# A decoder layer with a selective state-space scan: scan steps of eight states of one sequence, products summed by accumulating transposes, gate in token layout

### What does this kernel compute?

```python
# state-space block, D_IN = 1024, N = 16 states, K = 4 taps, R = 32
proj = x @ W_in.T;  u, gate = proj[..., :1024], proj[..., 1024:]
u = silu(conv_b + causal depthwise convolution of u with 4 taps)
ts, Bm, Cm = split(u @ W_x.T, [32, 16, 16]);  each divided by its root mean square
dt = softplus(ts @ W_dt.T + b_dt);  A = -exp(A_log)
state = state * exp(dt_t * A) + (dt_t * u_t) * B_t      # over 64 tokens, per channel and state
y_t = sum over states of state * C_t
y = (y + u * D) * silu(gate);  x = layernorm(x + y @ W_out.T)
# cross-attention, 8 heads of 64: softmax of keys over positions, of queries over the head
context = softmax(Wk @ ctx) @ (Wv @ ctx).T;  out = Wo @ (context applied to softmax(Wq @ x)) + bo
x = layernorm(x + out / |out| * g * 8)
# feed-forward, FF = 1792, weights in {-1, 0, 1} with scales
x = layernorm(x + (silu(x @ gate_w.T) * (x @ up_w.T)) @ down_w.T)
```

### What does the change do?

- A unit takes 8 states of one sequence (still 512 elements, still 32 units), so that a drive is two matmuls of 512 columns in place of four of 256.
- The halves of a product are no longer added: TensorE transposes each state's product and accumulates the transposes in PSUM, together with x * D. This gives y by token; the gate is projected by token, so one VectorE operation multiplies with it; TensorE transposes the result back and ScalarE copies it for the output projection.
- The gate's projection moves from the stage ahead of the scan into it.
- The 64 rows of ts, B, C are made by channel; squares and roots are ScalarE's, the means a matmul. C goes to DRAM and comes back broadcast to all partitions.
- dt's bias is a row of the matmul, softplus is exp, log and one VectorE operation (min and max); dt * x is made by GpSimd for 6 of 8 chunks, and split after the transposes.
- The residual x is added by transposes accumulated into the output's PSUM bank. All keys are finished inside the scan steps. Small inputs come in one packed load, gw is loaded after unit 8, uw and dw as before.

The core of the diff:

```diff
-DRING, SRING, PRING, QRING = 4, 4, 6, 4
-POOL_EVERY, POOL_LAST = 2, 28
-ADD_LAG, LAG = 3, 4
-GATED_LAG, OUT_LAG = 1, 2
+DRING, SRING, PRING, QRING = 3, 4, 3, 4
+DRIVES = 3
+SUM_LAG, GATED_LAG, BACK_LAG, COPY_LAG, OUT_LAG = 2, 3, 6, 7, 8
+DT_GROUPS = [(0, 2), (2, 4), (4, 8)]
 WARM = 5
 LN_EPS, RMS_EPS = 1e-5, 1e-6
...
 
...
 
             load("xt", xt[:, :, :], x_t)
             for p in range(PAIRS):
-                load(f"win{p}", win[:, :, 256 * p:256 * p + 256], w_in[p])
+                load(f"win{p}", win[:, p, :, :], w_x_half[p])
             load("wx", wx[:, :, :], w_x)
-            sp.wait_ge(wdt_zero, 1)
-            load("wdt", wdt[0:RK, :], w_dt)
-            for p in range(PAIRS, 2 * PAIRS):
-                load(f"win{p}", win[:, :, 256 * p:256 * p + 256], w_in[p])
+            load("wdt", wdt[0:RK + 1, :], w_dt)
...
-            for j in range(BC):
-                load(f"ctx_t{j}", ctx1[j][:, :, 0:64], ctx_t[j])
+            load("wo", wo_sb[:, :, :], wo)
+            sp.wait_ge(bcn_done, 1)
+            for b in range(BC):
+                sp.dma_start(c_mem[:, b, :], bcn[RK + NS:64, b, 0, :]).then_inc(c_stored, 16)
+            sp.wait_ge(c_stored, 16 * BC)
+            for g in range(NG):
+                load(f"c{g}", c_all[:, g * GS:(g + 1) * GS, :, :], c_mem[g * GS:(g + 1) * GS].partition_broadcast(P))
             load("wout", wout[:, :, :], w_out)
-            load("x_res", x1[:, :], x_tok)
-            load("us", us_sb[:, :], up_s)
-            for r in range(2):
-                load("bo", bo_sb[64 * r:64 * r + 64, :], bo)
-                load("gain", g8[64 * r:64 * r + 64, :], gain)
-
-            sp.wait_ge(gate_full, 2)
-            for r in range(2):
...
-                load("wk", wk_raw[64 * r:64 * r + 64, :], wk)
-            for j in range(BC):
-                for r in range(2):
-                    load(f"ctx{j}", c2[j][64 * r:64 * r + 64, :], ctx[j])
...
+            def x_times_d(p):
+                pair = slice(2 * p, 2 * p + 2)
+                pool.wait_ge(xs_done, p + 1)
+                pool.tensor_tensor(xd[:, pair, :], xs[:, pair, :],
+                                   dsk[:, pair].unsqueeze(2).to_broadcast([P, 2, P]), ALU.mult).then_inc(xd_done, 1)
+
+            need(pool, "const")
+            for p in range(PAIRS):
+                x_times_d(p)
+            pool.wait_ge(neg_exp, 1)
+            pool.tensor_scalar(neg_a[:, :, :], neg_a[:, :, :], -1.0, 0.0, ALU.mult, ALU.add).then_inc(neg_done, 1)
...
+            def diagonals(b, g):
                 pool.wait_ge(b_lo_done, 1)
+                states = slice(g * GS, (g + 1) * GS)
...
-                ins.then_inc(diag_done, 1)
-
-            for g in range(NG - 1):
-                diagonals(g)
...
+            def dt_times_x(d):
+
+                pool.wait_ge(dt_done, dt_group(d) + 1)
+                pool.wait_ge(du_t_full, d - 1)
+                pool.tensor_tensor(
+                    du[:, d % 2, :, :, :],
+                    dt[:, d, :].rearrange("p (b l) -> p b l", b=BC).unsqueeze(2).to_broadcast([P, BC, 2, L]),
+                    xs[:, d, :].rearrange("p (b l) -> p b l", b=BC).unsqueeze(2).to_broadcast([P, BC, 2, L]),
+                    ALU.mult).then_inc(du_done, 1)
 
             def products(u):
-
+                d, g, b = unit(u)
                 pool.wait_ge(scan_done, u + 1)
-                if u < NG:
-                    pool.wait_ge(cbc_done, u + 1)
-                if u >= PRING:
-                    pool.wait_ge(prod_used, u - PRING + 1)
-                g = u % NG
-                pool.tensor_tensor(prod[:, u % PRING, :, :], state[:, u % SRING, :, :],
-                                   c_all[:, g * GN:(g + 1) * GN, :], ALU.mult).then_inc(prod_done, 1)
-
-            def add_products(u):
-
-                pool.wait_ge(prod_done, u + 1)
-                to = prod[:, u % PRING, 0:GN // 2, :]
-                pool.tensor_tensor(to, to, prod[:, u % PRING, GN // 2:GN, :], ALU.add).then_inc(half_pool, 1)
+                if u < CHUNK:
+                    need(pool, f"c{g}")
+                if u >= BC * PRING:
+                    pool.wait_ge(sum_done, u // BC - PRING + 1)
+                pool.tensor_tensor(prod[:, u // BC % PRING, :, b, :], state[:, u % SRING, :, :],
+                                   c_all[:, g * GS:(g + 1) * GS, b, :], ALU.mult).then_inc(prod_done, 1)
...
+
+                    pool.wait_ge(proj_full, PAIRS)
+                    load_ffn("gw", gw, gate_w)
+
+            pool.wait_ge(att_full, len(ATT))
             load_ffn("uw", uw, up_w)
 
...
-            act.activation(rms[:, 1:3], rms[:, 1:3], ACT.Ln, bias=eps_rms[:, :], scale=1.0 / NS).then_inc(rms_log, 1)
+            act.wait_ge(ssm_full, 1)
+            act.activation(sq[0:64, :], ssm_ps[0:64, 0:P], ACT.Square).then_inc(sq_done, 1)
+            act.activation(neg_a[:, :, :], at["a"].rearrange("p (d n) -> p d n", d=DC), ACT.Exp).then_inc(neg_exp, 1)
+            act.wait_ge(mean_full, 1)
+            act.activation(rms[0:64, :], ssm_ps[0:64, P:2 * P], ACT.Ln, bias=eps_rms[0:64, :]).then_inc(rms_log, 1)
...
+            def softplus(k):
+
+                lo, hi = DT_GROUPS[k]
+                part = dt[:, lo:hi, :].rearrange("p c t -> p (c t)")
+                act.wait_ge(dt_full, k + 1)
+                act.activation(part, dt_ps[k][:, 0:P * (hi - lo)], ACT.Exp).then_inc(dt_exp, 1)
+                act.wait_ge(dt_exp, k + 1)
+                act.activation(part, part, ACT.Ln, bias=1.0).then_inc(dt_log, 1)
+
+            def du_high(d):
+                act.wait_ge(du_t_full, d + 1)
+                if d >= 4:
+
+                    act.wait_ge(drive_full, CHUNK * (d - 3))
+                act.activation(du_t[:, d % 4, :, :], prep_ps[:, 2 * P:4 * P].rearrange("p (b d) -> p b d", b=BC),
+                               ACT.Copy).then_inc(du_hi, 1)
+
+            def decays(q, half):
+                d, g = q // NG, q % NG
+                if half == 0:
+                    if q >= DRING:
+                        act.wait_ge(scan_done, BC * (q - DRING + 1))
+                    if g == 0:
+                        act.wait_ge(dt_done, dt_group(d) + 1)
+                for n in range(GS // 2 * half, GS // 2 * (half + 1)):
                     ins = act.activation(
-                        decay[:, u % DRING, n, :, 1:L],
+                        decay[:, q % DRING, :, n, 1:L],
                         dt[:, d, :].rearrange("p (b l) -> p b l", b=BC)[:, :, 1:L],
-                        ACT.Exp, scale=neg_a[:, d, g * GN + n:g * GN + n + 1])
+                        ACT.Exp, scale=neg_a[:, d, g * GS + n:g * GS + n + 1])
                 ins.then_inc(decay_done, 1)
 
...
+            def copy_y(d):
+                act.wait_ge(yb_full, d + 1)
+                if d >= 2:
+                    act.wait_ge(out_done, d - 1)
+                act.activation(y[:, d % 2, :], prep_ps[:, 0:P], ACT.Copy).then_inc(y_done, 1)
...
-            held = ssm_out
-            dve.tensor_scalar(tsn[:, :], held[:, 0:RK], rms[:, 0:1], None, ALU.mult).then_inc(tsn_done, 1)
...
+            dve.tensor_tensor(tst[0:RK, :], ssm_ps[0:RK, 0:P], rms[0:RK, :], ALU.mult).then_inc(tst_done, 1)
+
+            def both(x):
+                return x.rearrange("p (b l) -> p b l", b=BC).unsqueeze(2).to_broadcast([RK, BC, 2, L])
+
+            dve.tensor_tensor(bcn[RK:64, :, :, :], both(ssm_ps[RK:64, 0:P]), both(rms[RK:64, :]),
+                              ALU.mult).then_inc(bcn_done, 1)
+            dve.wait_ge(b_full, 1)
+            held_b = ssm_ps[:, 2 * P:2 * P + BC * NS].rearrange("p (b n) -> p b n", b=BC)
+            dve.tensor_copy(b_hi[:, :, :].bitcast(F32R), held_b).then_inc(b_hi_done, 1)
+            dve.wait_ge(b_hi_done, 1)
+            dve.tensor_tensor(b_lo[:, :, :], held_b, b_hi[:, :, :], ALU.subtract).then_inc(b_lo_done, 1)
+
...
+            def softplus(k):
+
+                lo, hi = DT_GROUPS[k]
+                part = dt[:, lo:hi, :].rearrange("p c t -> p (c t)")
+                dve.wait_ge(dt_log, k + 1)
+                dve.scalar_tensor_tensor(out=part, in0=part, scalar=LN_MOST, in1=dt_ps[k][:, 0:P * (hi - lo)],
+                                         op0=ALU.min, op1=ALU.max).then_inc(dt_done, 1)
+
+            def dt_times_x(d):
+                dve.wait_ge(dt_done, 1)
                 dve.tensor_tensor(
-                    diag_c[:, g * GN:(g + 1) * GN, :], ident[:, :].unsqueeze(1).to_broadcast([P, GN, P]),
-                    c_nrm[:, g * GN:(g + 1) * GN].unsqueeze(2).to_broadcast([P, GN, P]),
-                    ALU.mult).then_inc(diag_c_done, 1)
-
...
+            def du_low(d):
+
+                dve.wait_ge(du_hi, d + 1)
+                part = du_t[64:P, d % 4, :, :]
+                dve.tensor_tensor(part, prep_ps[64:P, 2 * P:4 * P].rearrange("p (b d) -> p b d", b=BC),
+                                  part.bitcast(F32), ALU.subtract).then_inc(du_t_done, 1)
+
...
             def scan(u):
```

(176 more changed lines are left out.)

561 lines of the change are left out of this document (218 added, 343 removed).

### What does the profiler show before the change?

One profiled execution on the slowest core, in us unless ns is written; L12 is line 12 of the kernel. 1 busy time (PEld: TensorE's weight loads), 2 busy tenths in 40 slices (PEclk: granted clock), 3 DMA queues, 4 the chain that ended last, 5 costly groups with the idle time before them and its releaser, 6 DMA issues.

```text
span 189.3 us, 3093 instructions; the slowest of 8 cores (186.7 to 189.3 us)
## 1 busy us (share of the span) xinstructions
PE 141.7 (75%) x773; PEld 109.2 (58%) x773; DVE 131.9 (70%) x244; ACT 92.8 (49%) x251; POOL 83.4 (44%) x102
## 2 busy tenths in 40 slices
PE   0297997683879648997396993979489878999860
PEld 0297994452766537666375871724158853888740
DVE  0024667999999999698998999246999544336543
ACT  2014448999786639676355750001347765133611
POOL 7700219867658657964375979102145500000000
PEclk9999999999679996999659999699999999999997
DMA  3999599997201000000000000895999200000001
GB/s 117 252 295 338 135 240 296 336 319 209 74 0 52 5 0 5 0 0 0 0 3 2 0 0 2 300 342 152 316 275 334 88 3 0 0 0 0 3 0 57
DMA packets 9825, 21.54 MB, mean 114 GB/s; under 512 B 3248, under 2 KB 7600, under 8 KB 8912
## 3 DMA queue, kind: packets, MB, share of 16 engines
q1 hardware_dynamic: 8224, 10.23, 18.8%
q0 software_dynamic: 864, 11.01, 17.9%
q10 hardware_dynamic: 720, 0.09, 0.3%
HBM read 21.07 MB, written 0.26 MB: 113 GB/s over the span
## 4 chain that ended last, share of the span: by engine, by line
PE 38%; DVE 29%; issue 15%; DMA 6%; ACT 5%; POOL 3%; SPq 2%; DVEq 1%; ACTq 0%; POOLq 0%
DVE state L704 9%; PE bank L1226 7%; DMA wx<-in_w_x 6%; PE bank L1180 3%; DVE prod L713 3%; PE bank L959 3%; PE bank L1017 3%; PE bank L1080 3%; PE bank L1247 3%; PE bank L1208 2%; PE bank L1158 2%; PE bank L941 2%; PE bank L1026 2%; DVE km L740 2%; DVE du L678 2%
## 5 line engine op out<-in xcount | busy, mean ns | idle before, releaser
L342 POOL TENSOR_TENSOR prod<-state,c_all 128x512 f32<-128x512 f32 x32 | 42.5, 1339 | 19.6 <-DVE state L704 17.6
L473 ACT ACTIVATE decay<-dt,neg_a 128x126 f32<-128x126 f32 x128 | 39.8, 389 | 12.0 <-DVE state L704 11.8
L704 DVE TENSOR_TENSOR_SCAN state<-decay,bank 128x512 f32<-128x512 f32 x32 | 38.2, 1207 | 0.7 <-PE bank L999 0.5
L1017 PE MATMUL bank<-prod,ident 128*128 128x128 f32 x128 | 23.5, 317 | 10.3 <-DVE y L721 9.0
L1017 PEld LDWEIGHTS bank<-prod,ident 128*128 128x128 f32 x128 | 20.9, 225 | 15.5 <-issue 14.9
L997 PE MATMUL bank<-diag_hi,du_t 128*128 128x256 f32 x64 | 22.5, 370 | 5.8 <-DVE state L704 3.4
L997 PEld LDWEIGHTS bank<-diag_hi,du_t 128*128 128x128 f32 x64 | 13.6, 212 | 11.0 <-issue 10.9
L999 PE MATMUL bank<-diag_lo,du_t 128*128 128x256 f32 x64 | 18.1, 302 | 0.0
L633 DVE SCALAR_TENSOR_TENSOR xs<-bank,cw,xs 128x126 f32<-128x126 f32 (+2 forms) x24 | 6.5, 337 | 16.1 <-ACT xs L413 16.1
L941 PE MATMUL bank<-xt,win 128*128 128x128 f32 x64 | 10.2, 330 | 9.5 <-DMA win<-in_w_in 8.3
L941 PEld LDWEIGHTS bank<-xt,win 128*128 128x128 f32 x64 | 9.7, 243 | 9.6 <-issue 9.6
(11 more groups left out here) (169 smaller groups left out, 296.5 us busy)
## 6 DMA issues: line engine op xcount, KB each, us to landing
win<-in_w_in SPq DMA_DIRECT2D x8, 512.0 KB, 10.2
gw<-in_gate_w POOLq DMA_DIRECT2D x2, 1792.0 KB, 20.5
uw<-in_up_w POOLq DMA_DIRECT2D x2, 1792.0 KB, 10.8
dw<-in_down_w POOLq DMA_DIRECT2D x2, 1792.0 KB, 15.2
wout<-in_w_out SPq DMA_DIRECT2D x1, 2048.0 KB, 14.2
gs_bc<-in_gate_s SPq DMA_DIRECT2D x1, 896.0 KB, 6.2
c<-in_ctx SPq DMA_DIRECT2D x4, 128.0 KB, 16.2
xt<-in_x_t SPq DMA_DIRECT2D x1, 256.0 KB, 2.5
```

The costliest lines, as they stand in the source:

```text
L342: pool.tensor_tensor(prod[:, u % PRING, :, :], state[:, u % SRING, :, :], c_all[:, g * GN:(g + 1) * GN, :], ALU.mult).then_inc(prod_done, 1)
L473: ins = act.activation(decay[:, u % DRING, n, :, 1:L], dt[:, d, :].rearrange("p (b l) -> p b l", b=BC)[:, :, 1:L], ACT.Exp, scale=neg_a[:, ...
L704: dve.tensor_tensor_scan(state[:, u % SRING, :, :].rearrange("p n t -> p (n t)"), decay[:, u % DRING, :, :, :].rearrange("p n b l -> p (n ...
L1017: mm = pe.matmul(sum_ps[:, 0:P], ident[:, :], prod[:, u % PRING, n, :], start=(g == 0 and n == 0), stop=(g == NG - 1 and n == GN // 2 - 1))
```

### What were the times without the change?

| | us |
|---|---|
| time, median of 3 (range) | 195.93 (192.03 to 196.74) |
| the profiled execution: span of its slowest core | 189.3 (cores 186.7 to 189.3) |
| busy PE / DVE / ACT / POOL | 141.7 / 131.9 / 92.8 / 83.4 |
| first scan starts, last scan starts | 37.6, 115.2 |
| DVE busy in 60:70, 70:80, 80:90, 90:100, 100:110 | 9.37, 8.75, 8.70, 9.63, 9.23 |
| POOL busy in the same windows | 6.72, 7.70, 5.85, 5.57, 7.88 |
| ACT busy in the same windows | 5.41, 7.50, 6.60, 4.76, 6.65 |
| PE busy in the same windows | 6.00, 8.92, 8.74, 7.12, 8.19 |
| late key matmuls (L1080) on the chain, from 125.30 | 3.43 |

### What was predicted before the run?

VectorE, the fullest engine in the scan stage, was to stop being the limit, leaving four engines close together. Savings of 5 + 14 + 4.5 = 23.5 us gave a span near 166 and a time of 172 us, range 164 to 182.

### Faster or slower?

The edit cost 1.4% of the run time.

| | before | after |
|---|---|---|
| time, median (range), us | 196.13 (192.03 to 196.74) | 195.16 (194.79 to 207.91) |
| profiled execution, slowest core, us | 189.3 | 193.7 |

The ratio of after to before is 1.0143 (95% interval 1.0099 to 1.0188): slower by 1.4%. It compares undisturbed executions only (191.5 to 193.4 us before, in all measurements, and 194.8 to 195.3 after), which is why it does not follow the two medians. 172 us had been forecast.

The account below looks back on a forecast made before the run.

Parts of the forecast that it names:

- The first scan: Stage one, up to the first scan: its new chain ready near 32 us for 37.64, 5 us saved.
- The scan stage: Stage two, 32 scan steps: VectorE no longer the limit, four engines close together, 65 us for 78.8, 14 saved.
- The rival that the prediction named: TensorE's in-order queue holds back drives: about 2.7 us a step, stage 86 us, about 200 us total; slower 0.02.
- From the start of the last scan to the first query: Stage three: 9 us for 13.6, with late key work earlier and the residual add gone, 4.5 saved.
- From the span to the time: Last step of the sum, whole kernel: a span near 166 us gives a time near 172.

### Why was the prediction wrong?

172 us were forecast and 195.16 measured. The main cause of the measured outcome: the change freed 16.2 us of VectorE in the scan stage and none of it came out, and two costs of 5 us each, the gate projection as a block inside the scan stage (which the forecast had counted only as work of TensorE) and half-speed query matmuls (which it had not named), outweighed the 5.5 us won at the stage's two ends.

**The first scan was forecast at 32 us and started at 35.3.** The chain of operations was read rightly; its small matmuls were priced at full clock. Before, gate matmuls filled TensorE's waits in 20 to 30 us (busy 9.93 us of 10, clock 1.00). After, it was busy 3.84 us there, the granted clock was 0.60 over the ten and 0.50 (1.2 GHz) from 25 to 40 us. With six matmuls of no use put into those waits the clock was 1.00 until 30 us, the first scan started at 32.2 us and the kernel took 192.34 us. So the gate's matmuls, among others, had kept the clock up where they stood. They were not free there: put back ahead of the scan in two blocks, they held the first scan back to 38.9 us. The Trainium skill, "TensorE: Matmul & The Clock Gate", section "What's actually happening", puts it as "the default state is throttled, and activity releases the throttle"; these rows agree.

**The scan stage was forecast at 65 us and took 83.8, against 78.8 before.** Here the forecast failed. It added up each engine's work, found four engines close together, the three that it put a number on at 56 to 60 us, and put 5 us on top for imperfect overlap. The sizes were too high for two of them (ScalarE 49.9 us busy, GpSimd 48.0) and too low for TensorE (67.9 for "near 60"), and VectorE lost 16.2 us of work in the stage where about 28 had been counted. But over the whole stage no engine was the limit by its amount. With half of the product transposes left out, TensorE was busy 62.8 us and the stage still took 82.9. For a part of it TensorE can have been the limit: it was busy 19.99 us of the 20 from 70 to 90 us. What the forecast did not price are the waits: VectorE's idle time went from 5.1 to 26.3 us. In the trace VectorE's jobs follow each other in the order of its queue. When it came to the gating of y it stood for TensorE's sums (9.6 us in all; once for 3.70 us, while TensorE ran key matmuls ahead of the sums and a drive had been ready for 2.5 us), at the low part of dt times x for ScalarE's copy (6.2 us), at the gate for ScalarE and TensorE (7.1 us), with scans standing behind; TensorE in its turn stood for scans (7.0 us in 60 to 120 us) and could not run ahead of them.

These waits hang together: each single edit moved them elsewhere. With sums ahead of key matmuls in TensorE's queue the wait at the gating fell by 1.2 us, others grew, and the kernel took 197.25 us. With dt times x made one step earlier and the gating one step later VectorE's waits fell, the stage took 79.1 us, and TensorE's leftover work took the gain back behind it (15.1 us to the first query for 9.1). With key work spread as before, GpSimd's wait for key maxima fell by 8.5 us and its wait for scans rose by 7.2.

**The gate's projection inside the stage** is the 5.0 us by which the stage is longer than before: taken out of it alone, the stage took 78.8 us, to the tenth what it took before the change, with TensorE busy 60.4 us (59.6 before). That it is the same to the tenth is in part chance, as VectorE still stood idle 21.7 us of it, for 5.1 before. The whole kernel gained only 0.9 us by it (194.24 us), as the first scan came 3.6 us later. In the changed kernel VectorE bounds the first half of the gate between its fourth scan and its fifth, whose drive is ready; the timeline shows both scans, the eight matmuls and the wait (start us, us, engine, line, operation, in brackets the idle time before it):

```profile
42.54 1.21 DVE L700 TENSOR_TENSOR_SCAN state<-decay,bank 128x512 f32<-128x512 f32 x1
42.89 5.09 PE L917 MATMUL bank<-wing,xt 128*128 128x512 f32 x8
...
47.42 0.80 PE L958 MATMUL bank<-diag_hi,du_t 128*128 128x512 f32 x1
...
48.79 0.43 DVE L686 TENSOR_SCALAR sg<-sg 128x512 f32<-128x512 f32 x1 [5.04 <-ACT sg L479]
49.13 1.21 DVE L700 TENSOR_TENSOR_SCAN state<-decay,bank 128x512 f32<-128x512 f32 x1
```

The drive behind the gate in TensorE's queue started at 47.42 us, after the gate's eight matmuls. The Trainium skill, "TensorE: Matmul & The Clock Gate", section "Step-by-step: what each phase is for", says that matmuls stay in program order and that only weight loads are pulled ahead; this order agrees.

**The rival that the prediction named**, TensorE's in-order queue holding back drives, came true in its size, 2.62 us a step (83.8 over 32) where it was priced at 2.7, and in half of its mechanism: TensorE's queue did hold VectorE up, but by the inputs of side jobs. For a drive VectorE stood 2.2 us in the whole stage. Its total of 200 us was too high, as both ends of the stage were won all the same.

**From the start of the last scan to the first query 9 us were forecast, and it took 10.3** (13.6 before), so that 3.3 us of the 4.5 came. The late key matmuls, 3.4 us of the chain before, are gone from it; no run separates them from the residual in PSUM.

**The query stage was left out of the sum, as if nothing in it had changed.** It took 37.2 us for 32.0. The change had replaced query matmuls of 128 rows, half of them zeros, by matmuls of 64 rows, with the same count and columns. One took 607 ns on average before and 1,103 ns after, at a granted clock of 0.50 from 128 to 148 us. With the 128 rows back alone, the granted clock was 0.99 or more from 132 us on, the stage took 32.0 us and the kernel 191.03 us. The idle gap ahead of them was the smaller part: with that gap filled and the clock at 1.00 when they began, it fell to 0.50 by 132 us, and the stage took 35.7 us.

**From the span to the time** 6 us were added. That came from setting a median time of 195.93 us beside a profiled span of 189.3; in the changed kernel's executions the time was 1.5 or 1.6 us above the slowest core's span. This slip made the forecast too high, and so hid some 4 us of the miss.

**What stays open** is the larger part of the miss, why the scan stage holds near 79 us even with the gate out of it. With the gate put back ahead of the scan, the queries on 128 rows, dt times x a step earlier and the gating a step later, all together, the kernel took 188.59 us and the stage 74.8 us with VectorE idle 16.2 us. That it is a ring of in-order waits among four engines is read from the waits and from how they moved; that no smaller cause stands behind them was not shown. No run gave the drives more than three PSUM banks or took the key matmuls out of the stage.

### What carries over to other kernels?

Where several engines work steps in lockstep, the busy time taken off the fullest one is at best an upper bound on the gain, not an estimate (here 16.2 us gave none): look for every place where its queue holds a side job that waits for another engine, and count the steps between that job and its input. Before matmuls are moved, read what they do where they stand: they may hold up the clock of that stage, and become the longest block in the queue they go to. A matmul of half the rows with the same columns was by itself no shorter here (589 ns for 592 at full clock), and it lost half the clock.

### What did the runs show of the hardware?

- Sixteen query matmuls of 64 rows by 512 columns, with TensorE busy 3.4 to 4.0 of each 4 us, ran at a granted clock of 0.50 (1.2 GHz) from 128 to 148 us; begun at 1.00 at 127.4 us in another run, they were at 0.50 at 132. Those of 128 rows, half of them zeros, in the same places ran at 0.99 to 1.00 (2.4 GHz) from 132 us on.
- At full clock four of the 64-row matmuls, on the two halves of the rows in turn, took 1.13 us where four of 128 rows took 1.88: two of them started together. The fall of the clock took this away again.
- Six added matmuls of no use made a kernel faster by 2.8 us (195.16 to 192.34 us); the granted clock was 1.00 in 20 to 30 us where it had been 0.60, and the first scan started 3.1 us earlier.
- An accumulating transpose of 128 x 128 float32 took 0.11 us on the chain at full clock (0.87 us for 8) and as much again at half clock (1.71 us for 8, in the run with the gating one step later); 128 of them kept TensorE busy 17.1 us, against 23.5 us before for as many identity matmuls.
